# Layer 1 normalisation in fused steps and eight pieces, and the second residual weights in two loads

**Profiler page.** How to read it: one execution, slowest core, us unless ns; L and a number is a source line. 1 busy time by engine, 2 the same in 40 slices (tenths; PEclk the granted TensorE clock), 3 DMA queues, 4 the chain that set the end, 5 groups by cost and what they waited for, 6 DMA issues and landing times.

```text
span 1258.5 us, 14845 instructions
## 1 busy us (share of the span) xinstructions
PE 1146.0 (91%) x4512; PEld 730.3 (58%) x4513; DVE 719.2 (57%) x1604; ACT 354.7 (28%) x623; POOL 132.8 (11%) x272
## 2 busy tenths in 40 slices
PE   4699999999999999984999999999999289999995
PEld 2355555664547888862565655656666155556662
DVE  3889888418714767674856641595776412322232
ACT  0011111133235777750010102560000032332332
POOL 3000000000000000000000000001232112323332
PEclk9799999989999999997999999999999589999998
DMA  9554353511112510106112110165443466464423
GB/s 247 201 179 146 130 176 102 169 52 33 50 48 79 181 42 1 33 1 181 58 57 66 57 50 1 50 184 190 121 114 102 133 219 239 134 214 138 138 87 99
DMA packets 51883, 141.59 MB, mean 113 GB/s; under 512 B 8588, under 2 KB 14892, under 8 KB 51572
## 3 DMA queue, kind: packets, MB, share of 16 engines
q1 hardware_dynamic: 39604, 107.39, 26.5%
q0 software_dynamic: 8480, 23.16, 5.9%
q10 hardware_dynamic: 3744, 10.35, 2.8%
HBM read 82.89 MB, written 62.27 MB: 115 GB/s over the span
## 4 chain that ended last, share of the span: by engine, by line
PE 78%; DMA 8%; DVE 7%; issue 2%; SPq 1%; DVEq 1%; ACT 1%; POOL 0%; ACTq 0%; POOLq 0%
PE PSA L1473 13%; PE PSA L1550 10%; PE PSA L1404 8%; PE PSA L1500 8%; PE PSA L1491 8%; PE PSA L1623 6%; PE PSA L1635 6%; PE PSA L1313 5%; PE PSA L1339 5%; DMA RX<-in_x 2%; PE PSA L1385 2%; DMA RW<-out,RW 1%; DVE RB L758 1%; PE PSA L1323 1%; DMA out<-RW 1%
## 5 line engine op out<-in xcount | busy, mean ns | idle before, releaser
L1473 PE MATMUL PSA<-RW2X 125*125 125x257 f32 x800 | 174.8, 381 | 5.5 <-DVE RW2X L814 4.8
L1473 PEld LDWEIGHTS PSA<-RW2X 125*125 125x125 f32 x800 | 149.7, 188 | 30.7 <-DVE RW2X L814 6.4
L1550 PE MATMUL PSA<-RW2X,RW 125*125 125x385 f32 (+1 forms) x360 | 122.4, 489 | 0.0
L808 DVE TENSOR_TENSOR RW2X<-RW2X 125x625 f32<-125x625 f32 x80 | 64.8, 811 | 88.2 <-ACT RW2X L1153 88.2
L1623 PE MATMUL PSA<-RW2X,RW 128*128 (+1 forms) x300 | 104.9, 501 | 7.0 <-ACT RW L1244 5.0
L1313 PE MATMUL PSA<-RW,RX 128*125 128x512 f32 x240 | 110.3, 610 | 0.9 <-ACT RX L1075 0.9
L747 DVE TENSOR_SCALAR RW2X<-RW2X 125x500 bf16<-125x500 int16 x375 | 99.5, 345 | 19.6 <-PE PSA L1339 11.3
L1500 PE MATMUL PSA<-RW2X,RX 128*125 128x384 f32 x320 | 108.2, 493 | 1.0 <-DVE RW2X L878 1.0
L1491 PE MATMUL PSA<-RW2X,RX 128*125 128x384 f32 x320 | 107.5, 495 | 1.4 <-ACT RX L1164 1.4
L1404 PE MATMUL PSA<-RW,RX 128*125 128x512 f32 x240 | 107.9, 605 | 0.0
L1635 PE MATMUL PSA<-RW2X,RW 128*128 x300 | 101.4, 488 | 1.4 <-DVE RW L1052 1.2
(11 more groups left out here) (270 smaller groups left out, 1303.7 us busy)
## 6 DMA issues: line engine op xcount, KB each, us to landing
xs_d<-RB SPq DMA_DIRECT2D x10, 3108.0 KB, 11.8
RW2X<-in_L_ffn_W SPq DMA_DIRECT2D x16, 1152.0 KB, 9.6
RW<-xs_d ACTq DMA_DIRECT2D x26, 388.5 KB
res_d<-RB SPq DMA_DIRECT2D x10, 448.0 KB
...
```

Source lines behind the costliest of these rows:

```text
L808: v.tensor_tensor(e[:, 0], e[:, 0], e[:, 1], ALU.max).then_inc(exp_joined, 1)
L1473: last = mm(ps[n % 7][0:TP, 0:XW], ering[:, (p * NT + m) % EBUF, 0, i * TP:(i + 1) * TP], xl[:, m, p // 2, :], start=(m == 0), stop=(m == ...
L1550: last = mm(ps[PAIR[t % 3][c]][0:TP, 0:DW - c], p2[m][:, t * TP:(t + 1) * TP], xl2[:, m, c, 0:DW - c], start=(m == 0), stop=(m == NT - 1))
```

**Old kernel.**

| | us |
|---|---|
| time, median of 3 runs | 1263.69 (1261.97 to 1264.41) |
| profiled execution, own time | 1260.24 |
| its span in the trace | 1258.5 |
| PE busy | 1146.0 (91% of the span) |
| DVE busy | 719.2 (57%) |
| ACT busy | 354.7 (28%) |
| POOL busy | 132.8 (11%) |

**Computes.**

```python
h = gat_conv(x, edge_index, W1, a_src1, a_dst1, b1, HEADS, HID, True)   # 4 heads of 256 columns
h = layer_norm(h, g1, be1)          # (h - mean) * rsqrt(var + eps) * g + b
h = jax.nn.relu(h)
h = h + (h0 @ Wr1 + br1)            # h0 @ Wr1 is computed early and kept in memory
h1 = h
h = gat_conv(h, edge_index, W2, a_src2, a_dst2, b2, 1, OUT_DIM, False)  # begins with h1 @ W2
h = layer_norm(h, g2, be2)
h = h + (h1 @ Wr2 + br2)
```

**Patch.**

**DVE.** The three operations L841, L842 and L845 of a tile become two of the scalar_tensor_tensor kind: `ln_gain` computes (h - mean) * g, which doesn't need `rstd`, and `ln_shift` computes that * `rstd` + b. For tile 0 the work is cut into eight pieces, which stand behind `weigh` of steps 72 to 79: two heads of the scale, two heads, one half of the statistics, the other half with the rest, and then the two halves of `ln_gain` and of `ln_shift`, in 512 columns each. The relu with the residual and the addition of `br1` (`late`) come after the last `weigh`.

**PE and ACT.** `turn_h1(0)` now stands after step 79. `h1_keep(0)` stands after the five `hb_keep` of the last pass. `res2(0)` waits for each half of `Wr2` by itself.

**SP.** The wait for `h1_ready` 1 and `res1_d[1]` now stand ahead of the wait for the end of the attention. `Wr2` is loaded in two halves of 384 columns (1.5 MB each), and between them stand the wait for `h1_ready` 2 and `res1_d[2]`.

```diff
             rows(sp, rsb, res1_d[0], res_loaded)
+            sp.wait_ge(h1_ready, 1)
+            rows(sp, rsb, res1_d[1], res_loaded)
             sp.wait_ge(tile_done, HT * PASSES)
...
-            sp.dma_start(wr2s, Wr2.rearrange("(k p) c -> p k c", p=128)).then_inc(ld_wr2, 16)
+            for m in range(2):
+                if m == 1:
+                    sp.wait_ge(h1_ready, 2)
+                    rows(sp, rsb, res1_d[2], res_loaded)
+                sp.dma_start(wr2s[:, :, m * D2:(m + 1) * D2],
+                             Wr2[:, m * D2:(m + 1) * D2].rearrange("(k p) c -> p k c", p=128)).then_inc(ld_wr2[m], 16)
...
             for t in range(NT):
-                sp.wait_ge(h1_ready, t + 1)
-                if t + 1 < NT:
+                if t >= 2:
+                    sp.wait_ge(h1_ready, t + 1)
+                if 2 <= t < NT - 1:
                     rows(sp, rsb, res1_d[t + 1], res_loaded)
...
-            def ln_norm(t):
+            def ln_gain(t, c0, c1):
+                own.link(v.scalar_tensor_tensor(hn[t % 2][:, c0:c1], hn[t % 2][:, c0:c1], mv[:, 0:1], bia[:, 1, c0:c1],
+                                                ALU.subtract, ALU.mult))
+
+            def ln_shift(t, c0, c1):
                 dve.wait_ge(rstd_ready, NT + t + 1)
-                own.link(v.tensor_scalar(hn[t % 2], hn[t % 2], mv[:, 0:1], rstd, ALU.subtract, ALU.mult))
-                own.link(v.tensor_tensor(hn[t % 2], hn[t % 2], bia[:, 1, :], ALU.mult))
-
-            def ln_out(t):
-                own.link(v.tensor_tensor(hn[t % 2], hn[t % 2], bia[:, 2, :], ALU.add))
+                own.link(v.scalar_tensor_tensor(hn[t % 2][:, c0:c1], hn[t % 2][:, c0:c1], rstd, bia[:, 2, c0:c1],
+                                                ALU.mult, ALU.add))
...
-            early = {3: ln_scale, 4: ln_stats, 5: ln_norm, 6: ln_out}
+            early = [[(ln_scale, 0, 2)], [(ln_scale, 2, 4)], [(ln_stats, 0)], [(ln_stats, 1)],
+                     [(ln_gain, 0, C1 // 2)], [(ln_gain, C1 // 2, C1)], [(ln_shift, 0, C1 // 2)], [(ln_shift, C1 // 2, C1)]]
+            late = [(ln_relu, 0, C1), (ln_bias, 0, C1)]
...
-                    if i - 1 - NT * (PASSES - 1) in early:
-                        early[i - 1 - NT * (PASSES - 1)](0)
+                    step = i - 1 - NT * (PASSES - 1) - 2
+                    if 0 <= step < len(early):
+                        for part, *span in early[step]:
+                            part(0, *span)
+            for part, *span in late:
+                part(0, *span)
...
-            h1_keep(0)
             for i in range(HT):
                 hb_keep(PASSES - 1, i)
+            h1_keep(0)
...
-                    if p == PASSES - 1 and m == NT - 2:
-                        turn_h1(0)
...
+                    if t == 0 and kk == 0:
+                        pe.wait_ge(ld_wr2[m], 16)
...
+            turn_h1(0)
             pe.wait_ge(ld_w2, 16)
...
-                    pe.wait_ge(ld_wr2, 16)
                     pe.wait_ge(hb_kept, HT * PASSES)
```

More of the change, by code:

```diff
@@ L333, in gnn_ffn @@
         ld_w2 = sem("ld_w2")
-        ld_wr2 = sem("ld_wr2")
+        ld_wr2 = [sem(f"ld_wr2_{m}") for m in range(2)]
         ld_a2 = sem("ld_a2")
@@ L815, in weigh, with ln_scale @@
                                        ALU.mult).then_inc(prob_ready, 1)
-            def ln_scale(t):
-                dve.wait_ge(hb_kept, HT * (PASSES - 2) + t + 1)
-                own.link(v.tensor_scalar(rden[:, t, :], hb[:, t, :, HC], 1e-16, None, ALU.add))
-                own.link(v.reciprocal(rden[:, t, :], rden[:, t, :]))
-                if t == 0:
-                    dve.wait_ge(ld_bias, 48)
-                if t == 1:
-                    dve.wait_ge(tile_done, HT * PASSES)
-                if t >= 2:
-                    dve.wait_ge(h1_turned, 2 * (t - 1))
-                for h in range(H):
+            def ln_scale(t, h0, h1):
+                if h0 == 0:
+                    dve.wait_ge(hb_kept, HT * (PASSES - 2) + t + 1)
+                    own.link(v.tensor_scalar(rden[:, t, :], hb[:, t, :, HC], 1e-16, None, ALU.add))
+                    own.link(v.reciprocal(rden[:, t, :], rden[:, t, :]))
+                    if t == 0:
+                        dve.wait_ge(ld_bias, 48)
+                    if t == 1:
+                        dve.wait_ge(tile_done, HT * PASSES)
+                    if t >= 2:
+                        dve.wait_ge(h1_turned, 2 * (t - 1))
+                for h in range(h0, h1):
                     last = v.scalar_tensor_tensor(hn[t % 2][:, h * HC:(h + 1) * HC], hb[:, t, h, 0:HC], rden[:, t, h:h + 1],
@@ L830, in ln_scale @@
                 own.link(last)
-            def ln_stats(t):
-                for m in range(2):
-                    own.link(v.bn_stats(bst[:, m, :], hn[t % 2][:, m * 512:(m + 1) * 512]))
-                v.memset(pause, 0.0)
-                own.link(v.bn_aggr(mv, bst))
-                v.tensor_scalar(veps, mv[:, 1:2], EPS, None, ALU.add).then_inc(var_ready, 1)
-            def ln_norm(t):
-                dve.wait_ge(rstd_ready, NT + t + 1)
-                own.link(v.tensor_scalar(hn[t % 2], hn[t % 2], mv[:, 0:1], rstd, ALU.subtract, ALU.mult))
-                own.link(v.tensor_tensor(hn[t % 2], hn[t % 2], bia[:, 1, :], ALU.mult))
@@ L844, in ln_out, with ln_stats @@
-            def ln_out(t):
-                own.link(v.tensor_tensor(hn[t % 2], hn[t % 2], bia[:, 2, :], ALU.add))
+            def ln_stats(t, m):
+                own.link(v.bn_stats(bst[:, m, :], hn[t % 2][:, m * 512:(m + 1) * 512]))
+                if m == 1:
+                    v.memset(pause, 0.0)
+                    own.link(v.bn_aggr(mv, bst))
+                    v.tensor_scalar(veps, mv[:, 1:2], EPS, None, ALU.add).then_inc(var_ready, 1)
+            def ln_gain(t, c0, c1):
+                own.link(v.scalar_tensor_tensor(hn[t % 2][:, c0:c1], hn[t % 2][:, c0:c1], mv[:, 0:1], bia[:, 1, c0:c1],
+                                                ALU.subtract, ALU.mult))
@@ L846, in ln_out @@
                 if t == 0:
                     dve.wait_ge(ld_br1, 16)
-                dve.wait_ge(res_loaded, 32 * (t + 1))
-                own.link(v.scalar_tensor_tensor(hn[t % 2], hn[t % 2], 0.0, rsb, ALU.max, ALU.add))
-                v.tensor_tensor(hn[t % 2], hn[t % 2], br1_bc, ALU.add).then_inc(h1_ready, 1)
-            early = {3: ln_scale, 4: ln_stats, 5: ln_norm, 6: ln_out}
+                last = v.tensor_tensor(hn[t % 2][:, c0:c1], hn[t % 2][:, c0:c1], br1_bc[:, c0:c1], ALU.add)
@@ L853, in _ @@
+                if c1 == C1:
+                    last.then_inc(h1_ready, 1)
+            early = [[(ln_scale, 0, 2)], [(ln_scale, 2, 4)], [(ln_stats, 0)], [(ln_stats, 1)],
+                     [(ln_gain, 0, C1 // 2)], [(ln_gain, C1 // 2, C1)], [(ln_shift, 0, C1 // 2)], [(ln_shift, C1 // 2, C1)]]
+            late = [(ln_relu, 0, C1), (ln_bias, 0, C1)]
             for i in range(PASSES * NT + 1):
@@ L882, in ln_tile @@
             def ln_tile(t):
-                ln_scale(t)
-                ln_stats(t)
-                ln_norm(t)
-                ln_out(t)
+                ln_scale(t, 0, H)
+                ln_stats(t, 0)
+                ln_stats(t, 1)
+                ln_gain(t, 0, C1)
+                ln_shift(t, 0, C1)
+                ln_relu(t, 0, C1)
+                ln_bias(t, 0, C1)
             ln_tile(1)
```

4 lines of the change are left out of this document (added).

**After the run.** Change in run time: -1.8%.

The changed kernel takes **1240.35 us** in the median of four runs (1239.15 to 1243.47), against 1263.82 for the kernel before (four runs, 1261.97 to 1264.41): a ratio of 0.9819 [0.9801, 0.9837], 23.5 us less. The forecast was 1239.0. The profiled execution has a span of 1239.7 us.

What follows compares the result with a forecast made beforehand. PE bounds the kernel, through waits at the attention's end and for tile 1's rows, then a halved clock. Terms 4.3, 17.3 and 3.4 make 25.0, less 0.3 at tile 2: 24.7 off 1263.69 gives 1239.0 us, range 1236 to 1241.5 (0.72).

Steps and rivals of the forecast that it cites:

- The attention's end and the turning of tile 0: Attention ends at about 559.1 and tile 0 is turned after it: proj(0) begins at 561.3 for 565.59, gaining 4.3 us.
- 0.7 us late: Bound on the attention's end: how late it would be if each fused half on DVE took 1.01 us.
- Rival B: DVE's eight pieces overrun the attention's steps, 0.3 us more each, costing PE 2.4 us: 1241.4; chance 0.06.
- Tile 1's rows: Rows issued at 559.5 land by 564.3, so PE's 17.13 us wait before tile 1's transposes goes entirely: 17.3 us.
- C: Tile 1's rows still come late, sharing engines with later transfers; PE waits some 11 us: 1250; chance 0.05.
- The clock: Without the pause before tile 1 PE's clock stays full, so tile 1 takes 12.05 us instead of 15.45: 3.4 us.
- Tile 2: DVE ends tile 2 at 583.5, level with PE's 583.7; a wait of 0.3 us taken, bounds none and 3.5.
- The rate of the five engines: DMA engines carrying the 125-partition loads run at 19 KB/us each, so the vectors land at 574.5 (bounds 571 to 578).
- POOL's step: POOL's rstd hides behind the first fused operation, which doesn't need it, so a tile takes DVE 8.95 us.
- SP's issues: SP's 7.52 us stop in issuing now stands ahead of transfers that nobody wants before 592.
- A: The wait moves to tile 2, whose rows land at 585; PE waits 3.9 us: 1242.7 (1241.5 to 1245); chance 0.14.
- D: Slower than before: Wr2's second half is late for res2(0), deciding from a landing at 614.8; 1266 at 617; chance 0.03.

Runs made afterwards that it cites:

- e6: The changed kernel with tile 1's rows between the vectors and the first half of Wr2, instead of ahead of both; 1251.81 us (one run).
- e2: The changed kernel with SP's old queue order and single Wr2 load, leaving only the DVE, PE and ACT changes; 1256.37 us, ratio 0.9943.
- e4: The changed kernel with br2 and the two vectors each loaded in two transfers of 112 and 13 partitions; 1240.66 us, ratio 0.9805.

**Why the prediction was right, and where it was off.**

The steps are told in the time of the prediction. The execution of after began its attention 2.55 us later than that of before (388.0 for 385.45), so 2.55 is taken off its starts.

**The attention's end and the turning of tile 0: right.** proj(0) was put at 561.3; it began at 563.90 - 2.55 = 561.35, and the term is 4.2 us for 4.3. The fused halves take 0.74 to 0.75 us and the step between starts is 0.78; 0.79 was taken. The last one ends at 559.5 - 2.55 = 557.0, as worked out, and the relu and `br1` at 559.5. The bound "0.7 us late" doesn't follow: two fused halves stand ahead of the weigh of step 78, so at 1.01 us it would be 0.4. Rival B is out: the list of PE's waits has none for `weigh`.

**Tile 1's rows: right.** From proj(0) to the transposes of tile 1 it is 574.30 - 563.90 = 10.4 us, for 27.6 before: 17.2, where 17.3 was forecast. The rows were there when DVE asked for them, so C is out. e6 shows what they were ahead of.

**The clock: right.** It stayed at 1.00, and tile 1's transposes and proj took their full-speed times. In e2, where the stop remained (14.74 us), they did not.

**Tile 2: mis-sized.** The prediction called it a level race and took 0.3 us; it was 1.4 on PE. From t1 to t2 it is 13.7 us for 15.45 before, so clock and wait together gave 1.7 instead of 3.4 - 0.3 = 3.1. Two terms were small, by 1.4 and 0.5 us, and together they used up the 0.2 that PE had left and made the rest of the wait.
- *The rate of the five engines.* 19 KB/us was taken, a mean of the kernel before. The vectors landed 14.9 us after the last of them was issued, and 256 KB in that time are 17.1 KB/us: between the 14.5 of each engine while all sixteen work (571 to 573: 232 GB/s) and the 23 where a third of them does (584 to 586: 121 GB/s). They were put at 574.5 and came at 578.49 - 2.55 = 575.9, 1.4 late and inside the bounds that were given (571 to 578). The bound of 3.5 us on the wait is the vectors' alone; at the same 15 KB/us the rows of tile 2 would land at 561 + 383 / 15 = 586.5 and PE wait some 5 us. They were not late.
- *POOL's step.* It was taken to hide wholly behind the first fused operation. POOL's L600 takes 1.52 us and `ln_gain` 1.27, and `ln_shift` waits 0.51 us for it, so a tile is 9.5 us on DVE and not 8.95 (or 8.9: L837 begins at 597.88 in its row, where the sum has 597.95):

```profile
565.98 1.52 POOL L600 TENSOR_TENSOR RK<-RK 125x1 f32<-125x1 f32 x1 [13.43 <-DVE RK L846]
```

The share of 0.33 at 584 to 586 is about five of sixteen engines still at work, as the 0.32 at 584 to 589 before. The Trainium skill's rule for it (page "DMA: Bandwidth & Descriptors", section "Why a DMA increments its semaphore by 16 and not by 1") puts 125 partitions on five engines, and e4's 112 and 13 on sixteen and thirteen. The trace of e4 agrees as far as it goes: the stretch at a third is gone and t2 comes 1.5 us sooner. By the rate for an engine that the same page of the Trainium skill gives ("Specifications", about 27 GiB/s) the vectors would have landed at an estimated 570 in the prediction. The trace has 575.9, and the measurement decides.

**SP's issues.** The prediction left the long issues to transfers that nobody wants early. Part of them fell on tile 2's rows (1.90 and 0.77 us), so that the second half of Wr2 was issued at 574.19 - 2.55 = 571.6 and not 568.6. It landed all the same at 585.9, for 586.

**The sum.** 24.7 us were forecast, 23.2 are in the trace up to tile 2 and 23.5 in the medians. The 1.4 of the forecast's miss (1240.35 for 1239.0) is the size of the two terms at tile 2; but the runs of one kernel differ by more, so that this match is luck as far as the record goes; the terms, read in the trace, are what bears the forecast out.

**A and D.** Of A the place came true, with 1.4 us in place of 3.9, but not its way: the halves landed in 19.1 and 14.2 us, not 22.1, and DVE did not wait for the rows of tile 2 at all, only for the vectors. D is out: PE had no wait in res2(0) in any run with halves.
